# Masked pass: a projection in three fp32r passes, and register outputs added by products of 64 rows

## What was changed

`wp` is split once into a high and a low part in fp32r. For every pair ScalarE's copy of the turned output becomes its high part, VectorE subtracts it from PSUM for the low part, and the projection is three fp32r products for each half of the depth in place of one in fp32. `reg_v` gets a second copy axis, masked by the side that the row belongs to and written by one VectorE operation per stream, so that one product of 64 rows and 128 output columns does what two of 32 rows and 64 did; the code has 4 such products per pair in place of 8. Outside of this several semaphores are merged into one each, with the same waits.

```diff
@@ -87,12 +87,13 @@
     nobody = np.full((P, TILES), B * L, np.float32)
     row, head = p % 32, np.arange(4)[None]
     reg_mask = ((row[:, None] // REG == head) | ((row[:, None] >= 4 * REG) & (head == 0))).astype(np.float32)
+    reg_side = np.stack([reg_mask * (p[:, None] // 32 % 2 == a) for a in range(2)], 1)
     reg_pick = 0.5 * ((row[:, None] < 4 * REG) & (row[:, None] % REG == np.arange(REG)[None])).astype(np.float32)
     other_row = (p[:, None] == 32 * head + HD1 + 1).astype(np.float32)
     half = np.diag(np.where(p % L < REG, 0.5, 1.0)).astype(np.float32)
     parts = dict(where=where.reshape(P, -1), place=place, tile_no=tile_no, nobody=nobody, ident=ident, band=band, head8=head8, head16=head16.reshape(P, -1), fold=fold,
                  par_head=par_head.reshape(P, -1), own_stream=own_stream,
-                 reg_mask=reg_mask, reg_pick=reg_pick, other_row=other_row, half=half, is_tok=is_tok, same_b=same_b,
+                 reg_mask=reg_mask, reg_side=reg_side.reshape(P, -1), reg_pick=reg_pick, other_row=other_row, half=half, is_tok=is_tok, same_b=same_b,
                  drop=drop.astype(np.float32), before=before, e_minus=e_minus)
     at, cols = {}, 0
     for name, a in parts.items():
...
@@ -1033,8 +1033,9 @@
     probT = sbuf(c, "mprobT", [P, 9, P])
     rs = sbuf(c, "rs", [P, 2, 8])
     o = sbuf(c, "o", [P, D])
-    oT = sbuf(c, "oT", [P, KT, P])
-    reg_v = sbuf(c, "reg_v", [P, 2, 4, HD1])
+    oT_hi, oT_lo = (sbuf(c, n, [P, KT, P], F32R) for n in ("oT_hi", "oT_lo"))
+    wp_hi, wp_lo = (sbuf(c, n, [P, KT, D], F32R) for n in ("wp_hi", "wp_lo"))
+    reg_v = sbuf(c, "reg_v", [P, 2, 2, 4, HD1])
     reg_all, reg_sum = sbuf(c, "reg_all", [P, 2, 4]), sbuf(c, "reg_sum", [P, 2])
     reg_w = sbuf(c, "reg_w", [P, 2, REG])
     ps = c.enter_context(nc.psum_tensor("mps", [P, 8, 512], F32))
@@ -1045,7 +1046,7 @@
     pr = ps[:, 5:7, 8 * VW:12 * VW].rearrange("p s (h d) -> p s h d", d=VW)
     poT, pT9 = ps[:, 7, 0:D].rearrange("p (k n) -> p k n", n=P), ps[:, 5, D:D + P]
     names = ("rq_set s_ps max_done sub_done exp_done pT_ps pT_done r_ps norm_step o_done "
-             "reg_step reg_done oT_ps oT_done x_ps xb_done x1_done x1T_ps x1T_done")
+             "reg_step reg_done oT_ps oT_hi oT_lo wp_hi wp_lo x_ps xb_done x1_done x1T_ps x1T_done")
     S = {n: sem(c, "m_" + n) for n in names.split()}
     S.update({n: room[n] for n in ("w_loaded", "rq_const", "rows_stored")})
     stored = [sem(c, f"m_stored{u}") for u in range(2)]
@@ -1200,16 +1201,14 @@
             if kk == 0:
                 pe.wait_ge(S["o_done"], i + 1)
                 pe.wait_ge(S["reg_done"], i + 1)
-                at_least(pe, S["oT_done"], i)
+                at_least(pe, S["oT_lo"], i)
             else:
                 pe.wait_ge(S["oT_ps"], i * 2 + 1)
             pe.matmul(poT[:, kk], o[:, kk * P:(kk + 1) * P], const("half"), start=True, stop=True)
-            for a in range(2):
-                row, out = 64 * kk + 32 * a, slice(64 * a, 64 * a + 64)
-                for s in range(2):
-                    m = pe.matmul(poT[out, kk, s * L:s * L + REG], reg_v[row:row + 32, s].rearrange("p h d -> p (h d)"),
-                                  reg_w[row:row + 32, s], start=False, stop=True, skip_group_check=True,
-                                  tile_position=(row, 64 * a))
+            row = slice(64 * kk, 64 * kk + 64)
+            for s in range(2):
+                m = pe.matmul(poT[:, kk, s * L:s * L + REG], reg_v[row, s].rearrange("p a h d -> p (a h d)"),
+                              reg_w[row, s], start=False, stop=True, skip_group_check=True, tile_position=(64 * kk, 0))
             m.then_inc(S["oT_ps"], 1)
 
         def turned_x(i, j):
@@ -1245,14 +1244,16 @@
             m.then_inc(S["r_ps"], 1)
 
         def projected(i):
-            pe.wait_ge(S["oT_done"], i + 1)
+            pe.wait_ge(S["oT_lo"], i + 1)
             at_least(pe, S["x1_done"], i)
             for kk in range(KT):
-                m = pe.matmul(px, oT[:, kk], wp[:, kk], start=(kk == 0), stop=(kk == KT - 1))
+                pe.matmul(px, oT_hi[:, kk], wp_lo[:, kk], start=(kk == 0), stop=False)
+                pe.matmul(px, oT_lo[:, kk], wp_hi[:, kk], start=False, stop=False)
+                m = pe.matmul(px, oT_hi[:, kk], wp_hi[:, kk], start=False, stop=(kk == KT - 1))
             m.then_inc(S["x_ps"], 1)
 
         scores(0, 0)
-        pe.wait_ge(S["w_loaded"], 32)
+        pe.wait_ge(S["wp_lo"], 1)
 
         def step(i, j):
 
@@ -1302,7 +1303,10 @@
             mask = const("reg_mask").unsqueeze(1).broadcast_to([P, 2, 4])
             dve.tensor_tensor(reg_all[:], pr[:, :, :, HD1], mask, ALU.mult).then_inc(S["reg_step"], 1)
             at_least(dve, S["oT_ps"], i * 2)
-            dve.tensor_tensor(reg_v[:], pr[:, :, :, 0:HD1], bc(mask, [P, 2, 4, HD1]), ALU.mult)
+            side = const("reg_side").rearrange("p (a h) -> p a h", a=2)
+            for s in range(2):
+                dve.tensor_tensor(reg_v[:, s], pr[:, s, :, 0:HD1].unsqueeze(1).broadcast_to([P, 2, 4, HD1]),
+                                  bc(side, [P, 2, 4, HD1]), ALU.mult)
             dve.wait_ge(S["reg_step"], i * 3 + 1)
             dve.tensor_reduce(reg_sum[:], reg_all[:], X, ALU.add).then_inc(S["reg_step"], 1)
             dve.wait_ge(S["reg_step"], i * 3 + 2)
@@ -1318,6 +1322,13 @@
             at_least(dve, stored[j % 2], kept(i, j))
             dve.tensor_tensor(x1[j][:], px, xb[j][:], ALU.add).then_inc(S["x1_done"], 1)
 
+        def out_low(i):
+            dve.wait_ge(S["oT_hi"], i + 1)
+            at_least(dve, S["x_ps"], i)
+            dve.tensor_tensor(oT_lo[:], poT, oT_hi[:].bitcast(F32), ALU.subtract).then_inc(S["oT_lo"], 1)
+
+        dve.wait_ge(S["wp_hi"], 1)
+        dve.tensor_tensor(wp_lo[:], wp[:], wp_hi[:].bitcast(F32), ALU.subtract).then_inc(S["wp_lo"], 1)
         softmax_top(0, 0)
 
         def step(i, j):
@@ -1329,11 +1340,14 @@
                 registers(i - 1)
             if more(i):
                 softmax_top(i + 1, (j + 1) % BODY)
+            if not isinstance(i, int) or i >= 1:
+                out_low(i - 1)
 
         each(dve, step)
         residual(PAIRS - 2, (PAIRS - 2) % BODY)
         outputs(PAIRS - 1)
         registers(PAIRS - 1)
+        out_low(PAIRS - 1)
         residual(PAIRS - 1, (PAIRS - 1) % BODY)
 
     @block.scalar
@@ -1355,7 +1369,7 @@
         def out(i):
             act.wait_ge(S["oT_ps"], i * 2 + 2)
             at_least(act, S["x_ps"], i)
-            act.copy(oT[:], poT).then_inc(S["oT_done"], 1)
+            act.copy(oT_hi[:], poT).then_inc(S["oT_hi"], 1)
 
         def turned(i):
             act.wait_ge(S["x1T_ps"], i + 1)
@@ -1364,6 +1378,8 @@
                              pxT[:, kk * P:(kk + 1) * P].rearrange("p (s t) -> p s t", s=2))
             m.then_inc(S["x1T_done"], 1)
 
+        act.wait_ge(S["w_loaded"], 32)
+        act.copy(wp_hi[:], wp[:]).then_inc(S["wp_hi"], 1)
         exps(0, 0)
 
         def step(i, j):
```

More of the change, by code:

```diff
@@ L225, in star_pass @@
             "p_key_loaded", "p_wv_loaded", "p_wo_loaded", "p_rest_loaded"))
-        condT_ps, condT_done, ak_ps, av_ps, av_done, avw_ps, avw_done = (sem(s, n) for n in (
-            "p_condT_ps", "p_condT_done", "p_ak_ps", "p_av_ps", "p_av_done", "p_avw_ps", "p_avw_done"))
+        cond_ps, condT_done, av_done, avw_done = (sem(s, n) for n in ("p_cond_ps", "p_condT_done", "p_av_done", "p_avw_done"))
         hi_done, g_step, g_root = (sem(s, n) for n in ("p_hi_done", "p_g_step", "p_g_root"))
@@ L261, in _ @@
                 m = pe.transpose(pst[:, 0, k * B:(k + 1) * B], cond[:, k * P:(k + 1) * P], ident[0:B, 0:B])
-            m.then_inc(condT_ps, 1)
+            m.then_inc(cond_ps, 1)
             pe.wait_ge(condT_done, 1)
-            for w, out, ready in ((wk, psa[:, 0], ak_ps), (wv, psa[:, 1], av_ps)):
+            for w, out in ((wk, psa[:, 0]), (wv, psa[:, 1])):
                 if w is wv:
@@ L270, in _ @@
                                       start=(k == 0), stop=(k == KT - 1))
-                m.then_inc(ready, 1)
+                m.then_inc(cond_ps, 1)
             pe.wait_ge(av_done, 1)
@@ L280, in _ @@
                                   wo[64 * a:64 * a + 64, n], start=True, stop=True)
-                m.then_inc(avw_ps, 1)
+                m.then_inc(cond_ps, 1)
         @block.vector
@@ L289, in _ @@
             dve.wait_ge(key_loaded, 64)
-            dve.wait_ge(condT_ps, 1)
+            dve.wait_ge(cond_ps, 1)
             dve.tensor_copy(condT[:].rearrange("p k b -> p (k b)"), pst[:, 0, 0:KT * B]).then_inc(condT_done, 1)
-            dve.wait_ge(ak_ps, 1)
+            dve.wait_ge(cond_ps, 2)
             dve.tensor_tensor(akT[:], psa[:, 0].rearrange("p (m b) -> p m b", b=B), bc(bk[:], [P, HT, B]), ALU.add)
-            dve.wait_ge(av_ps, 1)
+            dve.wait_ge(cond_ps, 3)
             dve.tensor_tensor(avT[:], psa[:, 1].rearrange("p (m b) -> p m b", b=B), bc(bv[:], [P, HT, B]),
@@ L299, in _ @@
```

(29 more changed lines are left out.)

## What the kernel has to compute

```python
def masked_attn(tok_mask):
    key_mask = jnp.concatenate([jnp.ones((Bx, REG), bool), tok_mask], axis=1)
    l = jnp.where(key_mask[:, None, None, :], logits, -jnp.inf)
    a = jax.nn.softmax(l, axis=-1)
    return jnp.einsum('bhqk,bkhd->bqhd', a, v)
x_pos = masked_attn(pos)
x_neg = masked_attn(~pos)
reg_out = (x_pos[:, :REG] + x_neg[:, :REG]) * 0.5
tok_out = jnp.where(pos[:, :, None, None], x_pos[:, REG:], x_neg[:, REG:])
out = jnp.concatenate([reg_out, tok_out], axis=1).reshape(Bx, Nx, Cx)
return out @ W_proj + b_proj
...
x = x + _L0_ffn_ref(_L0_cond_ref(x, cond_1024, ...), ...)
```

## Baseline

| | before |
|---|---|
| median of the timed runs | 1380.04 us |
| the profiled execution, its own time | 1386.2 us |
| span of the profile | 1384.3 us |
| TensorE busy, matmuls | 1235.1 us (89%) |
| VectorE busy | 780.3 us (56%) |
| ScalarE busy | 489.6 us (35%) |
| 740 to 800 us (masked pass): TensorE busy | 57.59 of 60 us |
| the same stretch: VectorE, ScalarE, GpSimd busy | 38.39, 27.82, 13.83 us |
| granted clock of TensorE in that stretch | 1.00 |

### Profiler output for the unedited kernel

One profiled execution on the slowest core, in us unless ns is written; L12 is line 12 of the kernel. 1 busy time (PEld: TensorE's weight loads), 2 busy tenths in 40 slices (PEclk: granted clock), 3 DMA queues, 4 the chain that ended last, 5 costly groups with the idle time before them and its releaser, 6 DMA issues. The chain is left out here.

```text
span 1384.3 us, 42799 instructions
## 1 busy us (share of the span) xinstructions
PE 1235.1 (89%) x17154; PEld 1145.2 (83%) x17154; DVE 780.3 (56%) x1513; ACT 489.6 (35%) x1012; POOL 251.8 (18%) x513
## 2 busy tenths in 40 slices
PE   6589999999999999961899999877999999799997
PEld 4589999999999999951677777767999999699997
DVE  2666666666666666633566666526444444457775
ACT  2133333333333333330344444322222222345553
POOL 0021111111111111112122222143000000024442
PEclk9899999999999999975899999869999999989999
DMA  5201111111111110116545454182111111415550
GB/s 175 49 11 35 33 33 33 33 33 33 33 33 33 33 33 26 31 35 132 139 107 114 106 126 106 45 173 72 31 29 28 27 30 30 124 52 175 168 173 23
DMA packets 96081, 94.50 MB, mean 68 GB/s; under 512 B 21746, under 2 KB 90611, under 8 KB 95824
## 3 DMA queue, kind: packets, MB, share of 16 engines
q1 hardware_dynamic: 92208, 85.81, 24.2%
q0 software_dynamic: 2688, 7.17, 1.8%
q10 hardware_dynamic: 1120, 0.59, 0.2%
HBM read 63.96 MB, written 30.15 MB: 68 GB/s over the span
## 5 line engine op out<-in xcount | busy, mean ns | idle before, releaser
L834 POOL TENSOR_TENSOR pkey<-prob,sm 128x256 f32<-128x256 f32 x128 | 74.6, 614 | 449.1 <-DVE sm L656 449.1
L1586 ACT ACTIVATE fk<-ph,rb 128x64 f32<-128x64 f32 x128 | 34.4, 314 | 168.4 <-PE ph L1493 168.3
L1351 ACT COPY mprobT<-mps 128x512 f32<-128x512 f32 x64 | 37.4, 585 | 122.1 <-PE mps L1194 122.1
L645 DVE TENSOR_TENSOR prob<-score,consts 128x528 f32<-128x528 f32 x64 | 44.8, 700 | 54.6 <-PE score L464 54.6
L1627 DVE TENSOR_SCALAR fk<-pm,ob 128x256 f32<-128x256 f32 x112 | 49.1, 480 | 46.8 <-PE pm L1510 46.8
L1508 PE MATMUL pm<-h_hi,ew_lo 128*128 128x256 f32 x224 | 65.6, 293 | 7.5 <-DVE h_lo L1632 7.5
L1493 PEld LDWEIGHTS ph<-fk,wh 128*128 128x128 f32 x512 | 65.1, 195 | 7.5 <-ACT fk L1586 6.7
L1493 PE MATMUL ph<-fk,wh 128*128 128x64 f32 x512 | 66.0, 273 | 5.9 <-ACT fk L1586 5.9
L1136 POOL TENSOR_TENSOR rq<-q_pad,rq_one 16x40 f32<-16x40 f32 x128 | 32.1, 250 | 190.1 <-PE mps L1177 163.4
L1534 PE MATMUL py<-w_hi,hid_lo 128*128 128x256 f32 x224 | 65.6, 293 | 0.0
L1535 PE MATMUL py<-w_lo,hid_hi 128*128 128x256 f32 x224 | 63.3, 282 | 0.0
(11 more groups left out here) (340 smaller groups left out, 4312.7 us busy)
## 6 DMA issues: line engine op xcount, KB each, us to landing
fk<-in_L_ffn_w SPq DMA_DIRECT2D x16, 1024.0 KB, 7.7
v_half<-fv_d SPq DMA_DIRECT2D x32, 272.0 KB, 4.4
fv_d<-x1T SPq DMA_DIRECT2D x16, 272.0 KB
xrow<-in_x SPq DMA_DIRECT2D x16, 256.0 KB, 2.7
fq_d<-x1T SPq DMA_DIRECT2D x32, 128.0 KB
fk_d<-x1T SPq DMA_DIRECT2D x32, 128.0 KB
mxrow<-in_x SPq DMA_DIRECT2D x16, 256.0 KB, 4.4
hx_d<-x SPq DMA_DIRECT2D x32, 128.0 KB, 3.1
```

Of the source, the lines that this page charges most:

```text
L645: dve.tensor_tensor(part, slots(half), band, ALU.add).then_inc(S["copied"], 1)
L834: m = pool.tensor_tensor(pkey[:, SPB * half:SPB * half + SPB, q], prob[u][:, half, q, :, 1 - q:1 - q + L], bc(sm[u][:, half, q], [P, SPB, ...
```

## Timing with the edit

The edit cost 0.87% of the run time.

The changed kernel took 1396.22 us (median of four runs, 1389.61 to 1397.59) against 1380.02 us for the kernel before (1373.75 to 1381.32). The ratio is 1.0087 with a 95% interval of 1.0054 to 1.012: about 12 us slower, 7 to 17. (A ratio here is not the quotient of the two medians, which stand 16.2 us apart.) The profiled execution took 1395.79 us. Times of one kernel spread over some 10 us from run to run, so the reasons are read from the period of the pairs in the traces and the ratios stand beside it.

What follows compares the result with a forecast made beforehand. It took the loop through projection, VectorE and turned output to bind, with TensorE close: -0.27 - 0.05 + 0.21 = -0.11 us per pair, about -2.5 to -4 us; with part of TensorE's -11, -4.5: 1375.5 us, range 1368 to 1382.

Steps and rivals of the forecast that it cites:

- One loop sets the pair's time: projection, VectorE, first half of the turned output: Masked pass: TensorE's first half of the turned output waits for VectorE's work after the projection; load follows reg_w by 0.07 us.
- The narrow and the wide register products: Register products of one half: eight records at 0.32 us become four at 0.22 to 0.32, gaining about 0.05 us per pair.
- Only the first half of the register products lies on the loop: Register products in the masked pass: the second half hides behind ScalarE's copy, so only the first half's gain counts.
- The second VectorE operation: Second reg_v operation ahead of reg_w, on the loop: adds 0.20 to 0.28 us per pair.
- The projection gives 0.27 us: Projection in the masked pass: 1.06 us per pair becomes 0.79 with six fp32r products, 0.27 less on the loop.
- The low part of the turned output costs nothing: Low part of oT, behind the softmax on VectorE: about half a microsecond of room before the projection, so no cost.
- the 1 us put down once for the split of the weight and the last pair: Splitting wp and the last pair's serial split: about 1 us, paid once.
- The whole comes out between -0.11 and -0.35 us per pair: Masked pass total per pair: -0.11 us if the loop binds, up to -0.35 if TensorE itself binds.
- The -0.35: Gain per pair if TensorE itself binds: up to 0.35 us, times 32 or -11 us.
- the VectorE term: The second reg_v operation on the loop, entered in the sum per pair as +0.21 us.
- one way to the other side: Dearer wide register products and a late last low part: together 0.2 us per pair, 6 us, 1386 us; slower had 0.13.

## Afterwards

### Why the prediction was wrong

The prediction was 4.5 us faster; the kernel became about 12 us slower. The main cause is the new register part: products of full width, dearer than the twice as many narrow ones that they replace, and a second VectorE operation on the loop. Run alone with the old projection it made the kernel slower by 0.67% (0.37 to 0.97), and each pair longer by 0.41 us, while the three-pass projection alone gave back 0.165 us per pair. The masked pass goes over 32 pairs of streams, and all sizes per pair are read from the steady pairs of the traces, where one takes about 7.28 us before.

Point by point:

- *One loop sets the pair's time: projection, VectorE, first half of the turned output.* Right. An unused VectorE operation put ahead of the register weights in the kernel before made each pair 0.21 us longer, although VectorE is busy for only 56% of the span.
- *The narrow and the wide register products: 0.32 us would become 0.22 to 0.32, a gain of 0.05 per pair.* This is the step that failed, and with the wrong sign. The four wide records hold TensorE's weight loader for 0.52 us in each half of the turned output, and the eight narrow ones for 0.32 us. The wide ones start singly, 0.108 to 0.112 us apart; the narrow ones start in twos, one two each 0.055 to 0.058 us. With the wide products and a single VectorE operation (half of `reg_v` left at zero) each pair was 0.20 us longer. With the same 64 rows but the columns split into two times 64, eight records again started in twos and took 0.32 us, and the 0.20 us were gone. So halving the number of records bought nothing: each one fills the whole width, takes twice as long, and has none beside it. The trace before had a row close to this: two full-width records of the turned output's own product held the loader 0.30 us, nearly as long as the eight narrow ones. The Trainium skill ("TensorE: Matmul & The Clock Gate", LDWEIGHTS) has the time of a weight load go with its columns and not with its rows, about P/1.2 ns for P columns; the trace agrees, as 32 and 64 rows took the same 0.32 us. By that figure 128 columns are 107 ns and 64 columns 53 ns, estimates, against the 0.108 to 0.112 us between wide loads and the 0.055 to 0.058 us between twos of narrow ones. The Trainium skill ("TensorEngine Tiling (Array Packing)", Key Properties) also says that different tiles can load weights and multiply in parallel; the trace fits this, as the twos appear where a half has two tile positions and not where it has one. Which two records make up a two is not shown.
- *Only the first half of the register products lies on the loop.* Right in its mechanism: with the wide products both halves grew by 0.20 us, the pair by 0.20 in all, and the wait of 0.27 us for ScalarE's copy that stood behind the second half was used up.
- *The second VectorE operation costs 0.20 to 0.28 us on the loop.* Right: 0.21 us per pair when added alone.
- *The projection gives 0.27 us.* Mis-sized. The six products were priced from the recurrence at 0.79 us, from the first start to the seventh. In the projection the first took 0.22 us to the second (0.20 in the recurrence), the others came 0.12 us apart as there, but from the last to the load of the next line, of another tile shape, went 0.20 us in place of 0.12. So TensorE was held 0.89 us. From its start to the start of the residual addition, which is what the loop sees, went 1.11 us in place of 1.26. Alone it measured -0.165 us per pair, and ratios of 1.000 (0.9973 to 1.0027) and 0.9955 (0.9921 to 0.9989) in two sets of runs. The mistake was to end the sum at a seventh product of the same kind, where the short burst ends at another line.
- *The low part of the turned output costs nothing.* Right: it ended 0.69 to 0.81 us before the projection began. Of the 1 us put down once for the split of the weight and the last pair the traces show nothing clear: the first residual addition started 0.56 us later in the changed kernel, but 1.98 and 0.03 us earlier in the two traces with the three-pass projection alone, which split the weight as well.
- *The whole comes out between -0.11 and -0.35 us per pair.* The -0.35 is no sum of its terms: without the VectorE term they give -0.32. With the measured terms the sum is +0.20 (wide products) +0.21 (second operation) -0.165 (projection) = +0.245 us per pair. The trace of the changed kernel has +0.255, or 8.2 us over 32 pairs.

The prediction had named one way to the other side, wider products dearer than narrow ones that run side by side and a late low part, together 0.2 us per pair. Its first half came true at just that size, the second did not; what was missing is that it would stand beside a full VectorE term, with less given back. The 8.2 us stand within the interval of the measured 12 us (7 to 17). What makes up the rest, if anything does, is open. The ratios do not order the kernels as the pairs do: by its pairs the new register part with the old projection should be 5 us slower than the whole change, and it measured 1.0067 against 1.0087. In the trace of the changed kernel TensorE's mean granted clock fell to 0.66 between 700 and 710 us and to 0.81 and 0.85 between 750 and 770 us, so part of that time ran at 1.2 GHz in place of 2.4; the two pairs there took 9.72 and 8.05 us in place of 7.88 and 7.49. The kernel before had 0.70 between 690 and 700 us and 1.00 from there to 890. Such stretches came in other traces at other places, and the new register part alone was slower with the clock at 1.00 from 670 to 900 us; none of the runs ties them to the change.

### What to carry to other kernels

Count a small matrix product by the columns that its weights fill and by what can run beside it, not by the number of instructions: merging two narrow ones into one that fills the array can cost more than it saves. An engine that is busy for half the time can still hold the loop, so a helper operation that prepares data for another engine has to be priced where its result is awaited. The price of a short burst of products is its inner distance plus the step in and the step out.

### What the runs showed of the hardware

- Four full-width fp32 records with 64 rows and only 5 moving columns held the loader 0.52 us, 0.13 us each; eight of 64 columns held it 0.32 us, 0.04 us each, with 32 rows or with 64, and with rows that two column positions share as well as with separate ones.
- In three lines of these traces weight loads started in groups as large as the number of tile positions in use: the full-width ones of the register part singly, one each 0.108 to 0.112 us; those of 64 columns at two positions in twos, one two each 0.055 to 0.058 us; those of 128 rows and 32 columns at four column positions (the first products of the scores), after the first eight, in fours, one four each 0.055 to 0.057 us.
- Six fp32r products of 256 columns stand for two fp32 ones at 0.89 against 1.06 us of TensorE time: three passes cost less than one in fp32, but by 16% only in a burst this short.
- The terms of the loop added up to within 0.01 us per pair in the kernels that combine them, while whole executions of one kernel spread over 10 us and more. Two blocks of runs of the same kernel gave 1.000 and 0.9955.
